# Two blocks on eight cores: bias products leave TensorE, and the last units and the front run in another order

## The diff under test

The mask bias becomes row 64 of the mask weight's tile. Row 0's logits keep their bias product (one row of ones against that tile, both tiles of the row ahead of the logits); row 1's are now computed in two steps, h m1 (64 wide), copied by ScalarE into a tile whose row 64 is one, and that times m2 with the bias row. The two output biases (of CHOOSE and GELU) are loaded to all partitions, multiplied by the gate and added to x by GpSimd after x has been normalised; their products on TensorE go. On TensorE row 1's feed-forward output moves behind the scores of unit 1, hits are turned after the hidden products, and in the last units the out-projection of unit 13 stands between the transposes and the turned reciprocals of unit 15, with the weighing of unit 14 behind them. VectorE's order around the first units follows.

```diff
@@ sync: loads
-            for dst, name in ((m1T, "m1T"), (m2, "m2")):
-                sp.dma_start(dst[0:DH, :], a[name]).then_inc(s_m12, 16)
+            sp.dma_start(m1T[0:RANK_MASK, :], a["m1T"]).then_inc(s_m12, 16)
             sp.wait_ge(cleared, 1)
-            sp.dma_start(bias[0:1, :], a["bias"]).then_inc(s_bias, 16)
+            sp.dma_start(m2_bias[0:RANK_MASK + 1, :], a["m2_bias"]).then_inc(s_m12, 16)
...
         def add_step(engine, n, r):
 
             engine.wait_ge(each["gated"][r], nth("gated", n))
+            if n in BIASED:
+                engine.wait_ge(each["biased"][r], nth("biased", n))
@@ vector
             next_stats(CHOOSE, 0)
+            normalise(ATTEND, 0)
             find_top(1, 0)
-            normalise(ATTEND, 0)
             find_hits(1, 0)
...
             rotate_swap(2)
+            rotate_cos(2)
+            row_max(0)
+            row_max(1)
             for half in range(2):
                 pick_hidden(1, half)
-            row_max(0)
-            row_max(1)
-            rotate_cos(2)
             invert(0)
+            rotate_swap(3)
+            rotate_cos(3)
+            row_max(2)
             apply_gate(CHOOSE, 1, bank[FEED_Y[1]][:, 0:T])
             add_step(dve, CHOOSE, 1)
-            row_max(2)
-            rotate_swap(3)
-            rotate_cos(3)
             row_max(3)
@@ gpsimd
+            def gate_bias(n):
+                pool.wait_ge(gate_done, n + 1)
+                pool.tensor_tensor(bias_gated[:, BIASED.index(n), :, :], gate[:, n, :, :],
+                                   bias[:, BIASED.index(n), :].unsqueeze(1).to_broadcast([P, ROWS, D]), ALU.mult)\
+                    .then_inc(bias_gate_in, 1)
+
+            def add_bias(n, r):
+                pool.wait_ge(bias_gate_in, BIASED.index(n) + 1)
+                pool.wait_ge(each["xn"][r], nth("xn", n))
+                pool.tensor_tensor(row_tiles(r), row_tiles(r),
+                                   bias_gated[:, BIASED.index(n), r, :].unsqueeze(1).to_broadcast([P, NT, D]), ALU.add)\
+                    .then_inc(each["biased"][r], 1)
...
             find_rstd(CHOOSE, 1)
+            pool.wait_ge(s_bias, 16)
+            gate_bias(CHOOSE)
+            add_bias(CHOOSE, 0)
+            add_bias(CHOOSE, 1)
             find_rstd(ATTEND, 0)
...
-                    for r in range(ROWS):
-                        pool.tensor_tensor(b2_gated[0:1, r, :], b2[:, :], gate[0:1, GELU, r, :], ALU.mult)\
-                            .then_inc(b2_gate_in, 1)
+                    gate_bias(GELU)
             find_rstd(GELU, 0)
+            add_bias(GELU, 0)
             find_rstd(GELU, last_row)
+            add_bias(GELU, last_row)
@@ scalar
+            act.dma_start(bias[:, :, :], a["bias"].to_broadcast([P, 2, D])).then_inc(s_bias, 16)
...
             modulate(CHOOSE, 1, bank[0][:, 0:T])
+            act.wait_ge(L[CHOOSE]["hm_ps"][1], 1)
+            act.activation(hm[0:RANK_MASK, :], bank[5][0:RANK_MASK, 0:T], ACT.Copy).then_inc(L[CHOOSE]["hm"][1], 1)
@@ tensor
+            def reduce_h():
+                pe.wait_ge(each["h"][1], nth("h", CHOOSE))
+                pe.matmul(bank[5][0:RANK_MASK, 0:T], m1[:, :], hT[:, 1, :], start=True, stop=True)\
+                  .then_inc(L[CHOOSE]["hm_ps"][1], 1)
+
+            def find_logits_1(j):
+                pe.wait_ge(L[CHOOSE]["hm"][1], 1)
+                pe.matmul(bank[3 + j][:, :], hm[:, j * P:(j + 1) * P], m2_bias[:, :], start=True, stop=True)\
+                  .then_inc(L[CHOOSE]["logits"][1], 1)
...
-            pe.wait_ge(s_bias, 16)
-            mask_bias(0, 0)
+            mask_bias(0)
+            pe.wait_ge(L[SCAN]["keep"][0], 1)
+            mask_bias(1)
             pe.wait_ge(gate_copied, 2)
             gate_products(CHOOSE, 7, 0)
             find_z(1)
...
-            find_logits(0, 0)
-            pe.wait_ge(L[SCAN]["keep"][0], 1)
-            mask_bias(0, 1)
-            find_logits(0, 1)
+            find_logits(0)
+            find_logits(1)
...
-            turn_hits(0, 0, 0)
-            pe.wait_ge(s_choose_w, 32)
+            pe.wait_ge(s_choose_w, 48)
             pe.wait_ge(mod_done, 6)
             find_hidden(0, 0)
-            turn_hits(0, 1, 5)
+            turn_hits(0, 0, 0)
             pe.wait_ge(gate_copied, 4)
             find_hidden(0, 1)
+            turn_hits(0, 1, 5)
...
-            feed_bias(0)
             pe.wait_ge(s_w2, 16)
             feed_out(0, 0)
             feed_out(0, 1)
-            pe.wait_ge(each["gated"][1], nth("gated", SCAN))
-            mask_bias(1, 0)
             to_d_major(CHOOSE, 1, halves(bank[0]))
             pe.wait_ge(gate_copied, 8)
             low_rank(4, 1)
-            find_logits(1, 0)
+            pe.wait_ge(uv_copied, 1)
+            reduce_h()
+            pe.wait_ge(each["gated"][1], nth("gated", SCAN))
+            find_logits_1(0)
+            to_d_major(ATTEND, 0, halves(bank[6]))
             pe.wait_ge(uv_copied, 2)
-            mask_bias(1, 1)
-            find_logits(1, 1)
-            to_d_major(ATTEND, 0, halves(bank[6]))
+            find_logits_1(1)
             find_hidden(1, 0)
...
                 if u == UNITS - 1:
-                    weigh(u - 1)
+                    project_out(u - 2)
                 pe.wait_ge(inv_done, u + 1)
...
             first_v(1)
-            pe.wait_ge(L[CHOOSE]["hid"][1], 2)
-            feed_bias(1)
-            for half in range(2):
-                feed_out(1, half)
             project(3)
             pe.wait_ge(L[ATTEND]["v"][0], 2)
             scores(1)
+            pe.wait_ge(L[CHOOSE]["hid"][1], 2)
+            for half in range(2):
+                feed_out(1, half)
...
             turn(UNITS - 2)
-            project_out(UNITS - 3)
             pe.wait_ge(each["h"][0], nth("h", GELU))
             turn(UNITS - 1)
+            weigh(UNITS - 2)
             weigh(UNITS - 1)
             project_out(UNITS - 2)
             project_out(UNITS - 1)
-            down_bias(0)
             up(0)
-            down_bias(1)
             down(0, range(0, 2))
```

More of the change, by code:

```diff
@@ L29 @@
 GATE_FLOOR = 0.25
-BIAS_ROWS = F + D
+RANK_MASK = 64
 FAR = 3e38
@@ L37 @@
 SCAN, CHOOSE, ATTEND, GELU = range(4)
+BIASED = (CHOOSE, GELU)
 V_COLS = 256
@@ L93, in program @@
         ones = sb("ones", [P, P])
-        bias = sb("bias", [P, BIAS_ROWS])
+        bias = sb("bias", [P, 2, D])
+        bias_gated = sb("bias_gated", [P, 2, ROWS, D])
+        m1 = sb("m1", [P, RANK_MASK])
         m1T = sb("m1T", [P, D])
-        m2 = sb("m2", [P, F])
+        m2_bias = sb("m2_bias", [P, F])
+        hm = sb("hm", [P, T])
         m12 = sb("m12", [P, F])
@@ L108, in program @@
         uv2 = sb("uv2", [P, FC, D])
-        b2 = sb("b2", [1, D])
-        b2_gated = sb("b2_gated", [P, ROWS, D])
         woT_gated = sb("woT_gated", [P, PAIRS, D])
@@ L160, in program @@
         s_wg = sem("scan_gate_loaded")
-        s_bias = sem("bias_rows_loaded")
+        s_bias = sem("output_biases_loaded")
         s_scan_w = sem("scan_output_weight_loaded")
@@ L192, in program @@
         uv2_gate_in = sem("low_rank_output_gated")
-        b2_gate_in = sem("low_rank_bias_gated")
+        bias_gate_in = sem("gated_biases")
         def phase(tag, *names):
@@ L200, in program @@
                    ("stats", "aggr", "eps", "rstd", "xn", "xT", "h", "gated", "x")}
-        COUNTED["y"] = (SCAN, CHOOSE, GELU)
+        COUNTED |= {"y": (SCAN, CHOOSE, GELU), "biased": BIASED}
         each = {n: by_row(n) for n in COUNTED}
@@ L208, in program @@
             SCAN: phase("scan", "z", "g", "keep", "gh", "scanned"),
-            CHOOSE: phase("choose", "logits", "top", "hits", "hitsT_ps", "hitsT", "first", "picked", "hidden", "hid"),
+            CHOOSE: phase("choose", "hm_ps", "hm", "logits", "top", "hits", "hitsT_ps", "hitsT", "first", "picked", "hidden", "hid"),
             ATTEND: phase("attend", "v_ps", "v"),
@@ L273, in _ @@
             sp.dma_start(row_tiles(1), a["x"][:, NT:2 * NT, :]).then_inc(s_x[1], 16)
-            for dst, name in ((m1T, "m1T"), (m2, "m2")):
-                sp.dma_start(dst[0:DH, :], a[name]).then_inc(s_m12, 16)
+            sp.dma_start(m1T[0:RANK_MASK, :], a["m1T"]).then_inc(s_m12, 16)
             sp.wait_ge(cleared, 1)
-            sp.dma_start(bias[0:1, :], a["bias"]).then_inc(s_bias, 16)
+            sp.dma_start(m2_bias[0:RANK_MASK + 1, :], a["m2_bias"]).then_inc(s_m12, 16)
             load_modulation(CHOOSE)
-            for dst, name in ((w1, "w1"), (first, "first")):
+            for dst, name in ((w1, "w1"), (first, "first"), (m1, "m1")):
                 sp.dma_start(full(dst), a[name]).then_inc(s_choose_w, 16)
@@ L283, in _ @@
             sp.dma_start(full(w2), a["w2"]).then_inc(s_w2, 16)
-            for dst, name in ((u1T, "u1T"), (v1, "v1"), (u2T, "u2T"), (v2, "v2"), (b1, "b1"), (b2, "b2")):
+            for dst, name in ((u1T, "u1T"), (v1, "v1"), (u2T, "u2T"), (v2, "v2"), (b1, "b1")):
```

(45 more changed lines are left out.)

## The computation

```python
h = layernorm(x) * (1 + cb) + sb              # CHOOSE
mask_logits = einsum('bl,lxy->bxy', h @ m1, m2) + mb    # m1 128x64, m2 64x8x64
quant_mask = argmax(mask_logits, axis=-1)
mid = relu(h . w1[group, quant_mask])         # one channel of each group
x = x + gb * (mid @ w2[quant_mask] + b2)
h = layernorm(x) * (1 + ca) + sa              # ATTEND
x = x + ga * attention(h, wq, wk, wv, wo)
h = layernorm(x) * (1 + cb) + sb              # GELU
x = x + gb * (gelu(h @ U1 @ V1 + b1) @ U2 @ V2 + b2)
```

## Baseline

| | before |
|---|---|
| time, median of 3 runs (lowest to highest) | 128.87 us (128.36 to 128.9) |
| profiled execution: its own time; span of its slowest core | 129.64 us; 127.8 us |
| spans of the eight cores | 125.0 to 127.8 us |
| TensorE busy | 118.2 us (93%) |
| VectorE busy | 87.1 us (68%) |
| ScalarE busy | 70.1 us (55%) |
| GpSimd busy | 60.3 us (47%) |
| chain that ended last | TensorE 78%, VectorE 7%, DMA 5%, ScalarE 4% |
| granted TensorE clock | 1.00 in every stage |

### Its profile

One profiled execution on the slowest core, in us unless ns is written; L12 is line 12 of the kernel. 1 busy time (PEld: TensorE's weight loads), 2 busy tenths in 40 slices (PEclk: granted clock), 3 DMA queues, 4 the chain that ended last, 5 costly groups with the idle time before them and its releaser, 6 DMA issues.

```text
span 127.8 us, 2512 instructions; the slowest of 8 cores (125.0 to 127.8 us)
## 1 busy us (share of the span) xinstructions
PE 118.2 (93%) x772; PEld 86.2 (67%) x772; DVE 87.1 (68%) x348; ACT 70.1 (55%) x218; POOL 60.3 (47%) x64
## 2 busy tenths in 40 slices
PE   5989979999999988799999999999999997969991
PEld 1545746876585855576886787688678765748991
DVE  6545668655779779986787669869766983914411
ACT  3122570373126626757855865685586576954450
POOL 4243170202434919968597867487588750000200
PEclk9999999999999999999999999999999999999999
DMA  3588997000000000000000000000000000000011
GB/s 77 109 209 249 283 294 297 12 0 0 0 0 0 0 0 5 3 0 3 0 3 5 0 0 0 5 0 3 3 0 5 0 0 0 0 0 5 0 44 41
DMA packets 3459, 5.28 MB, mean 41 GB/s; under 512 B 979, under 2 KB 2389, under 8 KB 3446
## 3 DMA queue, kind: packets, MB, share of 16 engines
q1 hardware_dynamic: 2948, 4.99, 13.3%
q0 software_dynamic: 64, 0.13, 0.6%
q10 hardware_dynamic: 434, 0.00, 0.2%
HBM read 4.86 MB, written 0.26 MB: 40 GB/s over the span
## 4 chain that ended last, share of the span: by engine, by line
PE 78%; DVE 7%; DMA 5%; ACT 4%; issue 3%; SPq 1%; POOL 1%; DVEq 0%; ACTq 0%
PE bank L1028 10%; PE bank L1076 10%; PE bank L1044 9%; PE bank L1014 7%; PE bank L1056 7%; PE bank L1102 6%; DMA x<-in_x_dram 5%; PE bank L883 3%; PE bank L888 3%; PE bank L1007 3%; PE bank L917 3%; PE bank L994 3%; PE bank L1061 3%; ACT turned L752 2%; PE bank L879 2%
## 5 line engine op out<-in xcount | busy, mean ns | idle before, releaser
L620 POOL TENSOR_TENSOR rope_b<-rope_s,rope_tab 128x512 f32<-128x512 f32 x16 | 20.4, 1273 | 18.4 <-DVE rope_s L457 16.6
L584 POOL TENSOR_TENSOR rstd<-var_eps,minus_half 128x2 f32<-128x2 f32 x8 | 5.9, 740 | 32.6 <-DVE var_eps L317 32.5
L629 POOL TENSOR_TENSOR qk<-rope_a,rope_b 128x512 f32<-128x512 f32 x15 | 19.1, 1276 | 1.2
L752 ACT ACTIVATE turned<-bank 128x512 f32<-128x512 f32 x32 | 17.4, 596 | 2.7 <-PE bank L1061 2.5
L1028 PE MATMUL bank<-hT,w_attn 128*128 128x256 f32 x64 | 16.7, 383 | 1.1 <-DVE rope_a L460 1.1
L1076 PE MATMUL bank<-turned,val 128*64 128x256 f32 (+1 forms) x128 | 13.9, 338 | 1.6 <-ACT turned L752 1.6
L761 ACT ACTIVATE probs<-bank,nmax 128x256 f32<-128x256 f32 x32 | 15.4, 481 | 0.0
L1044 PE MATMUL bank<-qk 64*128 64x128 f32 (+1 forms) x128 | 14.8, 350 | 0.1
L478 DVE CUSTOM_DVE_ANT_0 bank<-bank,causal 128x256 f32<-128x256 f32 x32 | 14.8, 464 | 0.0
L1076 PEld LDWEIGHTS bank<-turned,val 128*64 128x64 f32 x128 | 8.0, 136 | 8.9 <-issue 6.7
L759 ACT ACTIVATE probs<-bank,nmax 128x128 f32<-128x128 f32 x32 | 11.8, 370 | 3.8 <-DVE nmax L478 3.8
(11 more groups left out here) (117 smaller groups left out, 228.5 us busy)
## 6 DMA issues: line engine op xcount, KB each, us to landing
w_attn<-in_w_attn_dram SPq DMA_DIRECT2D x3, 512.0 KB, 8.2
wmod<-in_wmod_dram SPq DMA_DIRECT2D x4, 192.0 KB, 7.1
w<-in_w_dram SPq DMA_DIRECT2D x2, 256.0 KB, 6.7
rope_tab<-in_rope_dram SPq DMA_DIRECT2D x1, 512.0 KB, 9.0
woT<-in_woT_dram SPq DMA_DIRECT2D x1, 512.0 KB, 11.3
x<-in_x_dram SPq DMA_DIRECT2D x2, 128.0 KB, 4.4
out_dram<-x SPq DMA_DIRECT2D x2, 128.0 KB, 1.7
m<-in_m_dram SPq DMA_DIRECT2D x1, 128.0 KB, 7.6
```

The lines of the kernel that those rows point to most:

```text
L620: pool.tensor_tensor(rope_b[:, u % 2, :], rope_s[:, u % 2, :], rope_tab[:, 2:4, :].rearrange("p a t -> p (a t)"), ALU.mult)\
L629: pool.tensor_tensor(qk[:, u % QK_DEPTH, :], rope_a[:, u % 2, :], rope_b[:, u % 2, :], ALU.add)\
L752: act.activation(turned[:, h % 4, :], turn_bank(u, side)[:, :], ACT.Copy).then_inc(turned_out, 1)
```

## On the chip

The edit saved 2.8% of the run time.

| | before | after |
|---|---|---|
| time, median of 4 runs each (lowest to highest) | 128.88 us (128.36 to 129.7) | 125.51 us (125.11 to 128.28) |
| ratio of the two, 95% interval | | 0.9722 (0.9654 to 0.9791) |
| profiled execution: its own time; span of its slowest core | 129.64 us; 127.8 us (core 0) | 125.64 us; 123.8 us (core 4) |
| TensorE, GpSimd busy on that core | 118.2, 60.3 us | 113.9, 63.8 us |

What follows compares the result with a forecast made beforehand. TensorE was taken to bound nearly the whole span, with front and tail deciding: 128.87 - 2.3 (front) - 1.7 (tail) = 124.9, plus 0.3 us for the broadcast bias load, gave 125.2 us, range 123.8 to 127.0.

Steps and rivals of the forecast that it cites:

- Tail: Last units: reciprocals turned ahead of unit 14's weighing cover most of ScalarE's copies, 1.15 us; with gated-bias products 1.7 us.
- The gated bias products of the tail: End of kernel: two products of 0.43 us fall, but normalised row 1 then sets the end; 0.55 of 0.86 us counted.
- Up to the first projection: Front, until the first projection starts: bias products moved or removed, less a narrow product and copy, gain about 2 us.
- Row 0's second mask-bias product: Front: the 0.86 us product at 19.29 us moves ahead, to where TensorE still waits for VectorE.
- Row 0's output bias: Front, before the first projection: the product goes from TensorE and takes its 0.63 us with it.
- Row 1's two bias products: Front: two 0.86 us mask-bias products go; a narrow product (0.43 us) and a ScalarE copy (about 0.5 us) are added.
- First units: First projection to 53.3 us: VectorE busy nearly without a break, so row 1's output bias and new order buy little more.
- The 0.3 us added for the broadcast bias load: Crowded start of the kernel: loading the biases by broadcast was expected to cost 0.3 us.
- The counter-case: Front: GpSimd's gating and two additions take about 1.1 us each, late for row 0's addition; 129.6 us, slower 0.04.
- the front's first part: The stretch until the first projection starts, where about 2 us of the front's 2.3 us were to be gained.

## Review

### Why the prediction was right, and which of its terms were not

**The outcome and its main cause.** 125.2 us was predicted and 125.51 us measured, a ratio of 0.9722 (0.9654 to 0.9791). Main cause: the new orders, with 2.12 of the 3.39 us; the work taken from TensorE gave the rest. Counted on cores of before and of after that started alike, the stretch from the first modulation to the last addition fell from 115.70 to 112.31 us, that is by 3.39. The orders alone, with all products kept, took 2.12 of that. Putting the output-bias products back into the new kernel cost 0.82, and row 1's logits in one step 0.43; the three add up to 3.37. The largest single piece is the order of the last units: with the old order put back there alone the new kernel took 126.66 us and the stretch grew by 1.24 us.

The profile tempts to another reading: TensorE's busy time fell by 4.3 us (118.2 to 113.9) and the span by 4.0, as if the products removed were the gain. But the kernel with the orders alone issues as many TensorE instructions as before (772) and has most of the gain.

**Tail: right in its mechanism, and in its size partly by luck.** The forecast was that turning the reciprocals ahead of unit 14's weighing hides most of ScalarE's copies, 1.15 us. The stretch up to the last weighing fell by 1.27 us (61.59 to 60.32), but TensorE's wait there only from 1.16 to 0.36, by 0.80. The other 0.47 us came with the same order, from products ahead of that wait which now follow each other sooner: for one, from the turned reciprocals of unit 14 to the next product it is 0.44 us before (107.99 to 108.43 us on core 1) and 0.22 after (106.22 to 106.44). The forecast did not have this. The Trainium skill, "Perfetto Trace Analysis", section "Optimization Strategies", says that where the matmul engine idles for others, the work to improve is that of the engines blocking it. Here the blocking copies kept their length (1.09 us for two before, 1.08 after), and asking for them earlier was enough.

**The gated bias products of the tail: right mechanism, too large.** Of 0.86 us the forecast counted 0.55, since the normalised row 1 would then set the pace. It did: TensorE waits 0.32 us for it after, and the products back on TensorE cost 0.33 us. The forecast took row 1 to be ready 0.6 us before it was used. In the trace of the kernel before, VectorE ends it at 119.87 us (119.27 + 0.60) and TensorE takes it at 120.32, 0.45 us later:

```profile
120.32 0.38 PE L845 MATMUL bank<-ident,xn 128*128 128x128 f32 x2
```

**Up to the first projection: mis-sized by half.** About 2 us were forecast, 1.06 came (25.29 to 24.23). Three terms were too large:
- Row 0's second mask-bias product, moved ahead to where TensorE waits, was counted as 0.86 us gained; 0.59 came. From the first logits on the whole product was gained (15.80 us to the first projection with the orders alone, 16.65 before), but the logits themselves start 8.91 us after the first modulation in place of 8.64. In its new place the product stands ahead of row 1's scan gate. VectorE waits 0.53 us for that gate and takes the gated input just ahead of row 0's modulation (the first two lines below). Moving the product behind the gate, in the place of a filler product, gave 0.15 us back; the other 0.12 stays open.
- Row 0's output bias was to take its 0.63 us with it. It brought 0.07: without it TensorE waits 0.31 us for the picked hidden values, and the output's products then take 2.02 us in the chain in place of 1.78.
- Row 1's two bias products (1.72 us), less the narrow product and the copy, were to leave 0.79 us. They left 0.38 at the first projection. In the chain the narrow product takes 0.59 us and not 0.43, the copy with its hand-overs 0.55 (0.02 + 0.39 + 0.14) and not 0.5, with nothing put into TensorE's wait, and the first logits and the transposes behind them 0.21 us more than before (1.10 and 0.38 against 1.05 and 0.22).

On core 1 after, VectorE's gated input of row 1 ahead of row 0's modulation, then TensorE's wait ahead of row 0's feed-forward output, and the one that the narrow product and the copy leave:

```profile
14.74 0.43 DVE L396 TENSOR_TENSOR gh<-g,hT 128x256 f32<-128x256 f32 x1 [0.53 <-ACT g L719]
15.08 0.54 DVE L335 TENSOR_SCALAR hT<-bank,modT 128x256 f32<-128x256 f32 x1
...
23.51 2.02 PE L946 MATMUL bank<-w,hid 128*128 128x128 f32 x16 [0.31 <-DVE hid L388]
...
26.76 0.65 PE L912 MATMUL bank<-hT,m 128*64 128x256 f32 x2
27.97 1.10 PE L917 MATMUL bank<-m_bias,hm 128*128 128x512 f32 x2 [0.56 <-ACT hm L760]
```

**First units: the step that was wrong.** The forecast took VectorE as the limit from the first projection to unit 1's reciprocals, busy nearly without a break and with the same work after the change, so that TensorE's order and its 0.43 us product there would bring only 0.3 us. They brought 0.73 (18.49 to 17.76). VectorE was busy for 16.02 of the 19 us from 34 to 53 us on core 0 before, and it waits for TensorE in that stretch. In the old order row 1's product stood ahead of the scores that VectorE waited 0.65 us for, and with that product gone it waited 0.22. In the new order VectorE waits for the output behind that product, 1.44 us with it and 1.01 without. So the product was worth its 0.42 to 0.50 us in either order, and the order some 0.25.

The order's share did not come from idle spells. From VectorE's first swap for the rotation to the spreading of unit 1's reciprocals (33.24 to 50.04 us on core 1 before), VectorE was busy for 15.21 us and idle for 1.59; with the orders alone it was busy for 14.65 us and idle for 1.89, in all 0.26 less. What fell is above all the time of one small instruction, row 1's variance ahead of the attention. On all eight cores of the kernel before it took 0.83 to 0.84 us and ended just behind a pass of GpSimd's rotation; with the orders alone that pass is over before, and it took 0.17. Before (core 1), then the orders alone (core 0):

```profile
46.41 1.27 POOL L629 TENSOR_TENSOR qk<-rope_a,rope_b 128x512 f32<-128x512 f32 x1
...
46.86 0.84 DVE L317 TENSOR_SCALAR var_eps<-mean_var 128x2 f32<-128x2 f32 x1
```

```profile
47.32 0.17 DVE L317 TENSOR_SCALAR var_eps<-mean_var 128x2 f32<-128x2 f32 x1
```

With the old order of the first units put back into the new kernel it took 0.82 to 0.84 us again on all eight cores. Why it stood still beside that pass was not tested.

**What was not seen.** The 0.3 us added for the broadcast bias load can't be told from the spread of the start: the first modulation comes at 6.75 to 8.54 us on the eight cores before and at 6.77 to 8.43 after. The counter-case, GpSimd's passes coming late, did not arise. Each takes 0.72 to 0.73 us, not 1.1, and row 0's addition starts at 23.05 us, while the one that needs it comes behind an output that starts only at 23.51. Then GpSimd waits 2.27 us for the next variance:

```profile
23.05 0.73 POOL L608 TENSOR_TENSOR x<-x,bias_gated 128x256 f32<-128x256 f32 x1
24.62 0.73 POOL L608 TENSOR_TENSOR x<-x,bias_gated 128x256 f32<-128x256 f32 x1 [0.83 <-DVE xn L327]
27.61 0.70 POOL L588 TENSOR_TENSOR rstd<-var_eps,minus_half 128x2 f32<-128x2 f32 x1 [2.27 <-DVE var_eps L320]
```

The small errors went both ways: the front's first part was forecast some 0.9 us too large, the first units 0.4 too small, and 0.3 us were added for a load that doesn't show. That 125.2 came so close to 125.51 is in part luck: without those 0.3 us the sum was 124.9.

### What to carry to other kernels

Ask of each product removed what TensorE does in its place: of 0.63 us one brought 0.07, because a wait for another engine was behind it, while one of 0.43 us brought all of it, because another engine waited for what came next. Where the last wait is for copies, ask for them earlier and put independent work behind the request; here that was the largest piece and cost no instruction. An engine that is busy for most of a stretch is not its limit until its remaining waits have been read, and its instructions that take longer than elsewhere.

### What the runs showed that was not expected

From the first modulation on, at least four of the eight cores of before and of after agree to a few hundredths of a microsecond, and the others lose up to 1 us, nearly all of it ahead of the first logits. So pieces that no time can tell apart (0.15 or 0.23 us) can be read from such stretches; up to the first modulation the cores differ by 1.8 us. In the head the same product can also take twice as long on one core. Before, the mask-weight product on core 0 and on core 1:

```profile
11.06 1.91 PE L937 MATMUL bank<-m,m1T 128*128 128x512 f32 x2
```

```profile
8.38 1.02 PE L937 MATMUL bank<-m,m1T 128*128 128x512 f32 x2
```

The granted clock reads 1.00 on both cores in those stretches, which is the level of 2.4 GHz. Core 0's data came later (first modulation at 8.54 us, not 6.75), and it lost about 1 us by its first logits (9.63 us after the first modulation, 8.64 on core 1). Why its products were slow there is open. A page of one core, read alone, puts such a loss on the kernel.
